# The normalised output made by ScalarE with a scale and a bias per partition

**Profiler page.** One profiled execution on the slowest core, in us unless ns is written; L12 is line 12 of the kernel. 1 busy time (PEld: TensorE's weight loads), 2 busy tenths in 40 slices (PEclk: granted clock), 3 DMA queues, 4 the chain that ended last, 5 costly groups with the idle time before them and its releaser, 6 DMA issues.

```text
span 1661.3 us, 24076 instructions
## 1 busy us (share of the span) xinstructions
PE 1602.0 (96%) x7016; PEld 1266.0 (76%) x7016; DVE 1422.3 (86%) x2052; ACT 1071.8 (65%) x1622; POOL 125.2 (8%) x63
## 2 busy tenths in 40 slices
PE   6999999999999999999999999988999999999997
PEld 4778777787877788778878688866888767777775
DVE  6888888988889888898886987779777899999997
ACT  6776666756676666766664656556555667766774
POOL 0000000000000000000000201003001124320111
PEclk9999999999999999999998999999999999999999
DMA  9886667766677666776665766657676779889995
GB/s 357 330 332 232 246 227 263 277 244 227 231 274 275 232 227 251 279 257 227 249 228 198 257 233 224 241 212 253 253 249 232 258 275 348 316 327 360 363 374 209
DMA packets 62973, 442.23 MB, mean 266 GB/s; under 512 B 7184, under 2 KB 7952, under 8 KB 9680
## 3 DMA queue, kind: packets, MB, share of 16 engines
q1 hardware_dynamic: 61056, 438.33, 71.9%
q0 software_dynamic: 640, 2.10, 0.3%
q10 hardware_dynamic: 1232, 1.25, 0.3%
HBM read 439.55 MB, written 2.10 MB: 266 GB/s over the span
## 4 chain that ended last, share of the span: by engine, by line
PE 74%; DVE 14%; issue 7%; DMA 2%; ACT 2%; DVEq 1%; ACTq 0%; SPq 0%; POOL 0%; POOLq 0%
PE acc L866 17%; PE acc L868 16%; PE acc L867 16%; DVE mat_lo L579 7%; PE part L866 5%; PE part L868 5%; PE part L867 5%; PE dense L798 4%; PE natural L815 2%; DMA raw<-stream 2%; DVE normed_n L677 1%; ACT mat_hi L436 1%; DVE stats L650 1%; PE natural L811 1%; DVE sum_n L633 1%
## 5 line engine op out<-in xcount | busy, mean ns | idle before, releaser
L579 DVE TENSOR_TENSOR mat_lo<-raw,mat_hi 128x1024 fp32r<-128x1024 f32 x832 | 1000.0, 1228 | 175.4 <-ACT mat_hi L436 150.9
L436 ACT ACTIVATE mat_hi<-raw 128x1024 fp32r<-128x1024 f32 x704 | 732.0, 1056 | 238.4 <-PE acc L868 108.6
L866 PE MATMUL acc<-mat_hi,u_hi 128*128 128x512 f32 x1664 | 698.7, 420 | 38.8 <-DVE mat_lo L579 31.7
L868 PE MATMUL acc<-mat_hi,u_lo 128*128 128x512 f32 x1664 | 653.4, 393 | 0.0
L867 PE MATMUL acc<-mat_lo,u_hi 128*128 128x512 f32 x1664 | 652.2, 392 | 0.0
L866 PEld LDWEIGHTS acc<-mat_hi,u_hi 128*128 128x128 f32 x1664 | 314.8, 189 | 144.2 <-DVE mat_lo L579 47.7
L867 PEld LDWEIGHTS acc<-mat_lo,u_hi 128*128 128x128 f32 x1664 | 315.3, 189 | 76.9 <-issue 18.7
L868 PEld LDWEIGHTS acc<-mat_hi,u_lo 128*128 128x128 f32 x1664 | 314.3, 189 | 68.1
L443 ACT ACTIVATE mat_hi<-raw 128x512 fp32r<-128x512 f32 x256 | 159.1, 624 | 102.5 <-PE part L868 91.4
L591 DVE TENSOR_TENSOR row_sums<-row_sums,raw 128x512 f32 x256 | 176.3, 689 | 4.4
L412 POOL COPY x_res<-normed_n 128x512 f32 x24 | 80.6, 3360 | 1186.3 <-DVE normed_n L677 1186.3
(11 more groups left out here) (87 smaller groups left out, 687.5 us busy)
## 6 DMA issues: line engine op xcount, KB each, us to landing
raw<-stream SPq DMA_DIRECT2D x416, 1024.0 KB, 4.8
x_res<-stream SPq DMA_DIRECT2D x8, 256.0 KB, 11.0
out_blocks<-normed_n POOLq DMA_DIRECT2D x8, 256.0 KB, 2.8
w<-weights ACTq DMA_DIRECT2D x1, 512.0 KB, 8.5
b_conv<-conv_biases ACTq DMA_DIRECT2D x5, 64.0 KB, 16.5
partial<-last_biases ACTq DMA_DIRECT2D x1, 256.0 KB, 11.8
ident<-constants ACTq DMA_DIRECT2D x1, 128.0 KB, 11.0
b_mlp<-mlp_biases ACTq DMA_DIRECT2D x1, 2.0 KB, 6.5
```

Of the source, the lines that this page charges most:

```text
L436: nc.scalar.activation(mat_hi[:, k % SPLIT_SLOTS, :], raw[:, slot, start:start + GRANULE], ACT.Copy).then_inc(hi_done, 1)
L579: nc.vector.tensor_tensor(mat_lo[:, k % SPLIT_SLOTS, :], raw[:, slot, start:start + GRANULE], mat_hi[:, k % SPLIT_SLOTS, :].bitcast(f32), ...
L866: nc.tensor.matmul(target, u_hi[parity][:, tile(jt)], hi, start=start, stop=False)
L868: done = nc.tensor.matmul(target, u_lo[parity][:, tile(jt)], hi, start=False, stop=stop)
```

**Old kernel.**

| | before |
|---|---|
| median time, us (lowest to highest of 3) | 1664.64 (1663.4 to 1666.46) |
| span of the profiled execution, us | 1661.3 |
| TensorE busy | 96% |
| VectorE busy | 86% |
| ScalarE busy | 65% |
| GpSimd busy | 8% |
| HBM traffic over the span | 266 GB/s |

**Task.**

```python
def _layernorm(x, axis=-1, eps=1e-05):
    m = jnp.mean(x, axis=axis, keepdims=True)
    v = jnp.var(x, axis=axis, keepdims=True)
    return (x - m) / jnp.sqrt(v + eps)
...
x = _layernorm(x + _L0_gnn_ref(x, ..., adj, adj, ...))   # five products that matter
x = _layernorm(x + _L1_gnn_ref(x, adj, ...))             # convolution, degree-scaled
x = _layernorm(x + _L2_gnn_ref(x, adj, ...))             # convolution, degree-scaled
x = _layernorm(x + _L3_gnn_ref(x, adj))                  # hypergraph, adj transposed
```

**Patch.** The normalise step moves from VectorE to ScalarE, at the same places. VectorE subtracted the mean and multiplied by `rstd` in one instruction for each of the four tiles of 128 x 128. Now VectorE makes `shift` = -mean * `rstd` in one instruction of 128 x 4 at the end of its norm step, and ScalarE computes `Identity(rstd * sum_n + shift)` for each tile, after the step root and before the step operand.

```diff
@@ places of the steps, unchanged: split_places
-VECTOR_STEPS = {MLP_U: 0, MLP_LAST: 12, CONV_1: 15, CONV_2: 16, HYPER: 15}
+VECTOR_STEPS = {MLP_U: 0, MLP_LAST: 13, CONV_1: 16, CONV_2: 17, HYPER: 16}
...
+        shift = sb("shift", [P, TILES])
...
@@ ScalarE, tail_step
+                elif step == "normalise":
+
+                    act.wait_ge(rstd_ready, norm_tail + 1)
+                    for c in range(TILES):
+                        done = nc.scalar.activation(normed_n[:, tile(c)], sum_n[:, tile(c)], ACT.Identity,
+                                                    bias=shift[:, c:c + 1], scale=rstd[:, c:c + 1])
+                    done.then_inc(normed, 1)
...
-                order = ("scale_out", "scale_in", "leaky1", "leaky2", "leaky3", "root", "operand")
+                order = ("scale_out", "scale_in", "leaky1", "leaky2", "leaky3", "root", "normalise",
+                         "operand")
...
@@ VectorE, tail_step, at the end of the step norm
-                    rstd_made = nc.vector.reciprocal(rstd[:], better_root[:])
-                    rstd_made.then_inc(rstd_ready, 1)
-                elif step == "normalise":
-                    dve.wait_ge(rstd_ready, norm_tail + 1)
-                    for c in range(TILES):
-                        done = nc.vector.tensor_scalar(normed_n[:, tile(c)], sum_n[:, tile(c)],
-                                                       moments[:, c, 0:1], rstd[:, c:c + 1],
-                                                       ALU.subtract, ALU.mult)
-                    done.then_inc(normed, 1)
+                    signalled(nc.vector.reciprocal(rstd[:], better_root[:]))
+                    wait_own()
+                    nc.vector.scalar_tensor_tensor(shift[:], moments[:, :, 0], -1.0, rstd[:], ALU.mult,
+                                                   ALU.mult).then_inc(rstd_ready, 1)
```

More of the change, by code:

```diff
@@ L566, in _ @@
             finale, = turn_of(GROUPS[-1], HALF).tails
-            for step in ("scale_out", "root"):
+            for step in ("scale_out", "root", "normalise"):
                 tail_step(finale, step)
@@ L738, in split_turn @@
             def split_turn(turn):
-                order = ("leaky1", "leaky2", "leaky3", "sum", "moments", "norm", "normalise", "operand")
+                order = ("leaky1", "leaky2", "leaky3", "sum", "moments", "norm", "operand")
                 counts = {tail.stage: [0] for tail in turn.tails}
@@ L782, in _ @@
             count = [0]
-            for step in ("sum", "moments", "norm", "normalise"):
+            for step in ("sum", "moments", "norm"):
                 tail_step(finale, step, count)
```

**Estimate beforehand.** VectorE was taken to set the pace in the short turns and last two sweeps, TensorE in turns working ahead. Terms +3.5, +4.5, +2, -2 and -2 summed to +6 us, taken as +4: 1668.5 us, range 1660 to 1675.

**Outcome.** Slower: a run takes 1.2% more time than it did.

The changed kernel takes 1684.16 us (median of 4, 1680.46 to 1685.2), the kernel before beside it 1664.6 us: a ratio of 1.012, 95% interval 1.0107 to 1.0132. The profiled execution of the changed kernel spans 1678.8 us, that of the kernel before 1661.3, so the two traces show 17.5 us of the loss. The profiled execution of the changed kernel was the shortest of its four; the other three ran at a mean granted clock of 0.984 to 0.986 instead of 0.990, and no trace of them shows where their further 2.7 to 4.7 us went.

The account below looks back on a forecast made before the run.

Parts of the forecast that it names:

- The mechanism in the short turns: Short turns: ScalarE waits for the shift and normalises before its next split, so VectorE idles 1.35 us, 0.6 us later.
- the turn that the forecast worked out: Turn with three splits from 1117.90: the next split would end at 1122.2, VectorE resuming at 1122.25 instead of 1121.70.
- The size in the short turns: Six short turns together cost +3.5 us; three where root, norm and normalise share a place, 1.5 us each, +4.5.
- The long turns of the first convolution, Long turns of the fifth sweep: Turns that also work ahead for the next sweep: TensorE sets the pace and hides everything, so no loss.
- The long turns of the second convolution: Two splits lie between norm and normalise, ScalarE has its operand, VectorE nets about 0.5 us: four turns, -2 us.
- Length of the normalise: ScalarE's normalise in each tail was taken as 1.28 us, as four scaled copies take.
- Boundaries between sweeps and the final tail: Four boundaries between sweeps and the final tail lengthen by about 0.4 us each: +2 us.
- The last sweep: Its seven turns could gain about 0.5 us each, but transfers hold 0.91 there, so -2 us.
- slack that no row showed: Over the whole kernel, the summed +6 us was taken as +4 for slack the forecaster could not see.
- The extra VectorE instruction: Each of 32 tails gains one small VectorE instruction, about 0.2 us, against four lost, 1.11 us.
- The main rival: Some 17 VectorE-bound tails keep 0.8 us each as splits run ahead, ending at 1651 us; faster was given 0.22.

**Why the prediction had the direction and the mechanism right and the size wrong.**

The main cause: ScalarE works in program order, and the normalise, with its wait for VectorE's shift, was put ahead of the rounding split that VectorE needs next. VectorE idles meanwhile (2.66 us per tail where root, norm and normalise share a place, 1.50 us in the short convolution turns), in stretches where VectorE sets the pace. The proof is a kernel with the same instructions on the same engines in which ScalarE merely makes that split first and normalises behind it: 1665.0 us, a ratio of 1.0001 to the kernel before (0.9986 to 1.0016), against 1684.16 us and 1.012 for the change. That zero is a net result: about 4 us at two boundaries between sweeps stay lost in that kernel and are won back elsewhere, as told below.

Right:

- That the change would be slower (the likeliest outcome in the forecast, at 0.47), and that less work for VectorE would not help. VectorE's share fell from 86% to 83% of the span, and the time rose.
- The mechanism in the short turns. In the turn that the forecast worked out, VectorE was to idle 1.35 us for the split behind the normalise; it idled 1.50, with a normalise 0.37 us longer than reckoned.
- The size in the short turns, but in part by luck. The forecast charged the three short turns of the fifth sweep with 4.5 us and the six of the convolutions with 3.5; in the traces they lost 4.8 and 3.8. It had reckoned with a normalise of 1.28 us, though. In the trace of the kernel without the bias, where the normalise took that long, the same turns lost 3.5 and 1.6 us. A normalise priced too short and a delay priced too long cancelled.
- The long turns of the first convolution, in which TensorE sets the pace. They were to lose nothing, and lost 0.0 us.
- The long turns of the second convolution, where two splits lie between norm and normalise, were to give back 2 us; they gave back 1.4.

Wrong was the size: 1668.5 us was forecast, at most 1675, and 1684.16 was measured. The step that failed is the sizing of the terms, the length of the normalise above all. The first point below lies inside the losses of all places; the others are places that were missed or had too little:

- Length of the normalise. It was taken as 1.28 us for four, by the row of the operand's scaled copies, which carry one value per partition. With two, a scale and a bias, it took 1.65. With the bias left out (so without subtracting the mean) the four took 1.28 us and the kernel 1674.94 us, 9.2 less. So a kernel whose normalise has the length that the forecast had used lands just inside its range. The forecast's sum of 6 us lacked 11.6 of the traces' 17.6; the length accounts for most of that. The Trainium skill, page "ScalarE: Activation LUTs", section "What ACT_TABLE_LOAD costs", says that each per-partition pointer operand adds about 93 ns to an instruction. The trace agrees: the median is 387 ns for the operand's copies and 479 ns for the normalise.
- Boundaries between sweeps and the final tail. The forecast gave them 2 us, 0.4 each, as a longer chain, and counted four boundaries where a normalise leads into the next sweep; there are three. They took 5.1: -0.5, +2.2 and +2.7 us at the boundaries, and 0.7 at the end (the span behind the last variance instruction is 6.6 us before and 7.4 after). TensorE, starved, then also ran at a lower clock, as shown below. With the split put ahead of the normalise, the boundaries into the second convolution and the last sweep still lost 2.1 and 2.0 us, so about 4 of these 5.1 us aren't the order of the queue.
- Long turns of the fifth sweep. That TensorE sets the pace and hides everything there was the step; they lost 2.5 us, since root, norm and normalise share a place there too. VectorE idles 2.67 us per tail and hands TensorE its remainder late: TensorE's waits in these turns come to 1.7 us, against none in the kernel before.
- The last sweep. It was to give back 2 us; in the profiled execution its turns lost 2.8. With ScalarE normalising in that sweep alone, the kernel took 1666.14 us, a ratio of 1.0014 (0.9999 to 1.0028). The trace shows one way to a loss: the normalise (1.43 us in the chain of waits) and the split behind it delay the last use of a raw buffer, and the next load into it, of 8.54 us there, starts later. It stays open how much of this is scatter of the transfers: the same turns lost 0.4 us in the trace without the bias.

By place, the losses add up to the traces' 17.5 us: short turns 4.8 + 3.8, long turns of the second convolution -1.4, boundaries and end 5.1, long turns of the fifth sweep 2.5, last sweep 2.8, together 17.6. The sum came to +6 and was cut to +4 for slack that no row showed; that cut went the wrong way.

The extra VectorE instruction that makes the shift was priced at 0.2 us in a tail. Added alone to the kernel before, it shows 0.2 us in the trace per turn in which VectorE sets the pace, and the kernel took 1669.99 us, a ratio of 1.004. So the term was right in size, but the forecast netted it against VectorE's saving and did not see that it is a few microseconds by itself. That the kernel with the split ahead loses nothing although it makes the shift suggests that the relief of VectorE is worth about as much, once ScalarE's queue no longer spends it.

The main rival, that ScalarE's free third lets its splits run ahead and the kernel ends at 1651 us, failed: the splits can't run ahead of an instruction that stands before them in the same queue, and that instruction waits for the shift that VectorE makes at the same place or one or two granules earlier. The free third was real (ScalarE was 65% busy), but the queue left no way to use it there.

The Trainium skill, page "Perfetto Trace Analysis", section "Optimizing Scalar/DVE Operations", says that with a saturated VectorE, moving work to ScalarE may make sense. Here VectorE was saturated where the change acted, and the move cost 1.2% in one order and nothing in the other.

**What to carry to other kernels.**

Before moving a step to an engine with time to spare, look at which instruction of that engine stands behind the new one, and who waits for that. If the moved step waits for the engine that it is to relieve, put it behind the work which that engine needs next; here that took the loss away, and no gain came of it. Price the moved instruction by a row of the same form, per-partition operands included.

**What the runs showed of the hardware that was not expected.**

TensorE's clock fell at two boundaries between sweeps at which the kernel before kept it. The timeline of the changed kernel at the start of the last sweep, and below it the stretches behind that wait (columns as for the stretches above; the clock is the third number from the end):

```profile
1482.97 0.60 PE L870 MATMUL acc<-mat_hi,u_hi 128*128 128x512 f32 x1 [3.10 <-DVE mat_lo L588]
1483.37 0.63 PE L871 MATMUL acc<-mat_lo,u_hi 128*128 128x512 f32 x1
...
1483.80 0.63 PE L872 MATMUL acc<-mat_hi,u_lo 128*128 128x512 f32 x1
1484.22 0.63 PE L870 MATMUL acc<-mat_hi,u_hi 128*128 128x512 f32 x1
```

```profile
1482.90:1486.50 3.60, 3.53 (x9) 2.76 (x10) 3.60 (x5) 2.88 (x4) 0.00 (x0) 0.54 0.65 228
1486.50:1490.00 3.50, 3.50 (x17) 2.91 (x16) 2.78 (x3) 2.39 (x3) 0.00 (x0) 0.98 0.95 379
```

After a wait of 3.10 us, matmuls start 0.42 us apart and the granted clock is 0.54, near the lower level of 1.2 GHz, before it returns to 0.98, near 2.4 GHz. In the kernel before, the waits there were 1.32 and 0.49 us, matmuls started 0.23 us apart, and the clock in the stretch behind them was 1.00. Some eight matmuls at 0.2 us more each are about 1.6 us of the 2.7 lost at this boundary. At the start of the second convolution the wait was 2.92 us and the clock behind it 0.63. With the split ahead of the normalise the clock fell at the same two boundaries, behind waits of 2.60 and 1.76 us: up to four matmuls later they started 0.42 or 0.43 us apart, in stretches of a granted clock of 0.56 and 0.67.

GpSimd's copy of the normalised block became five times faster in the mean with no change to it. The page's group of before and the one of after:

```profile
L412 POOL COPY x_res<-normed_n 128x512 f32 x24 | 80.6, 3360 | 1186.3 <-DVE normed_n L677 1186.3
```

```profile
L413 POOL COPY x_res<-normed_n 128x512 f32 x24 | 15.9, 665 | 1261.3 <-ACT normed_n L487 1261.3
```

Before, 15 of the 24 copies ran beside VectorE's remainders almost throughout and took 2.0 to 10.0 us; after the change 20 fall wholly into VectorE's idle time behind the normalise and take 0.61 or 0.62 us, the other four 0.92 or 0.93. The Trainium skill, page "GPSIMD Engine Reference", section "1. Specifications", says that GpSimd shares its SBUF interfaces with VectorE, with contention from VectorE instructions that have two SBUF inputs, as the remainder has. The two groups agree with that; no run here took VectorE's instruction away alone.
